# Scaled probabilities split in SBUF and transposed by DMA in the last stage

## The edit

For blocks 2 to 29, TensorE no longer transposes the float32 probabilities into PSUM, and ScalarE and VectorE no longer take the float16 halves out of that bank. Instead the halves are made from the probabilities in SBUF, in the step in which they become ready: ScalarE writes the high half after its exponentials and GpSimd's product, VectorE the low half at the end of its step, before it begins the next. Two DMA transposes then bring them to the layout of the product PV two steps later. Blocks 0, 1, 30 and 31 stay as they were. Some waits on loads are merged, so that several loads raise one semaphore.

```diff
--- before.py
+++ after.py
@@ -256,7 +256,7 @@
         cproj = raw1[:, 0:KI * D].bitcast(F16).rearrange("p (t k n) -> p t k n", t=2, k=KI)
 
         names = ["small", "late", "in0", "in1", "in2", "in3", "conv0", "conv1", "fc0", "fc1", "out0", "out1",
-                 "cproj0", "cproj1", "ctx", "wk", "wv", "wq", "wo"]
+                 "cproj0", "cproj1", "ctx_kv", "wq_wo"]
         landed = {n: sem(f"landed_{n}") for n in names}
         SMALL, LATE = 6, 7
         p_const = sem("p_const")
@@ -362,9 +362,9 @@
 
             sp.wait_ge(p_whi, PIECES)
             sp.wait_ge(p_wlo, PIECES)
-            sp.dma_start(ctx_raw, ctxT.rearrange(kn, p=P)).then_inc(landed["ctx"], 16)
-            sp.dma_start(wk_raw, Wk.rearrange(kn, p=P)).then_inc(landed["wk"], 16)
-            sp.dma_start(wv_raw, Wv.rearrange(kn, p=P)).then_inc(landed["wv"], 16)
+            sp.dma_start(ctx_raw, ctxT.rearrange(kn, p=P)).then_inc(landed["ctx_kv"], 16)
+            sp.dma_start(wk_raw, Wk.rearrange(kn, p=P)).then_inc(landed["ctx_kv"], 16)
+            sp.dma_start(wv_raw, Wv.rearrange(kn, p=P)).then_inc(landed["ctx_kv"], 16)
 
         def prep_pool(pool):
             pool.memset(mhalf[:, :], -0.5).then_inc(p_const, 1)
@@ -562,7 +562,7 @@
 
         def att_hi(act, n):
             name, dst, raw, scale = WEIGHTS[n]
-            act.wait_ge(landed[name], 16)
+            act.wait_ge(*((landed["ctx_kv"], 16 * 3) if n < 3 else (landed["wq_wo"], 16 * 2)))
             act.activation(dst[:, 0], raw, ACT.Copy, scale=scale).then_inc(p_whi, 1)
 
         def att_lo(dve, n):
@@ -638,14 +638,14 @@
             tile(B - 1, 1, x1_dram[0])
 
             kn = "(k p) n -> p k n"
-            sp.dma_start(wq_raw, WqT.rearrange(kn, p=P)).then_inc(landed["wq"], 16)
-            sp.dma_start(wo_raw, Wo.rearrange(kn, p=P)).then_inc(landed["wo"], 16)
+            sp.dma_start(wq_raw, WqT.rearrange(kn, p=P)).then_inc(landed["wq_wo"], 16)
+            sp.dma_start(wo_raw, Wo.rearrange(kn, p=P)).then_inc(landed["wq_wo"], 16)
             sp.wait_ge(x2t_stored, 16)
             sp.dma_start(xT[:, :, :, :], x2t_dram[0]).then_inc(x2t_landed[0], 16)
 
             sp.wait_ge(h_used, TILES)
             sp.dma_start(we_raw[:, :, :], We.rearrange(kn, p=P)).then_inc(w_landed["we"], 16)
-            sp.dma_start(wg_raw[:, :, :], Wg.rearrange(kn, p=P)).then_inc(w_landed["wg"], 16)
+            sp.dma_start(wg_raw[:, :, :], Wg.rearrange(kn, p=P)).then_inc(w_landed["we"], 16)
             sp.wait_ge(x1_done, SUBS * TILES)
             sp.dma_start(x1_dram[TILES - 1], xs[:, 1, :, :]).then_inc(x1_stored, 16)
 
@@ -880,9 +880,8 @@
             act.wait_ge(p_wlo, PIECES + 3)
             for n in (3, 4):
                 att_hi(act, n)
-            act.wait_ge(w_landed["we"], 16)
+            act.wait_ge(w_landed["we"], 16 * 2)
             act.activation(we_w[:, 0, :, :], we_raw[:, :, :], ACT.Copy, scale=W_SCALE).then_inc(c_hi, 1)
-            act.wait_ge(w_landed["wg"], 16)
             act.activation(wg_w[:, 0, :, :], wg_raw[:, :, :], ACT.Copy, scale=W_SCALE).then_inc(c_hi, 1)
             act.wait_ge(mt_lo, TILES * KD)
             for job, bd, n, scale in ((K_JOB, kbd, 0, K_SCALE / (W_SCALE * CTX_SCALE)),
@@ -1170,6 +1169,7 @@
         wg_raw = cb_("wg_raw", [P, KD, E])
         ex = cb_("ex", [P, 4, HEADS, KEYS])
         oh, seen = cb_("oh", [P, 2, E], BF16), cb_("seen", [P, E], BF16)
+        prhl = cb_("prhl", [P, 2, 2, PAIRS * P], F16)
 
         S_B, PT_B, PV_B, T3_B = bank[1:5]
         VW_BANK = (bank[0], bank[4], bank[5], bank[7])
@@ -1179,7 +1179,7 @@
         PV_SCALE = 1.0 / (PROB_SCALE * W_SCALE)
 
         x7_landed = sem("x7_landed")
-        w_landed = {n: sem(f"w_landed_{n}") for n in ("we", "wg", "be")}
+        w_landed = {n: sem(f"w_landed_{n}") for n in ("we", "be")}
         x1_landed = [sem(f"x1_landed{n}") for n in range(RING)]
         out_stored = [sem(f"out_stored{n}") for n in range(RING)]
         c_hi, c_lo, c_mask, c_ones = sem("c_hi"), sem("c_lo"), sem("c_mask"), sem("c_ones")
@@ -1187,6 +1187,8 @@
                                                            sem("rs3_done"), sem("xn3_done"))
         nm3_done, nb3_done = sem("nm3_done"), sem("nb3_done")
         pt_tr, pt_hi, pt_lo = sem("pt_tr"), sem("pt_hi"), sem("pt_lo")
+        ph_hi, ph_lo = sem("ph_hi"), sem("ph_lo")
+        pr_landed = [sem(f"pr_landed{n}") for n in range(2)]
         x3_hi, x3_lo = sem("x3_hi"), sem("x3_lo")
         t3_tr, t3_hi, t3_lo = sem("t3_tr"), sem("t3_hi"), sem("t3_lo")
         x3_landed = [sem(f"x3_landed{n}") for n in range(2)]
@@ -1213,6 +1215,16 @@
         def real(j):
 
             return 0 <= j < NSUB
+
+        FIRST_BY_DMA = 2
+
+        def probs_by_dma(v):
+
+            return FIRST_BY_DMA <= v < BY_DMA
+
+        def probs_count(v):
+
+            return v + 1 if v < BY_DMA else FIRST_BY_DMA + v - BY_DMA + 1
 
         def a_over(eng):
 
@@ -1242,6 +1254,13 @@
                     nx = z + RING
                     sp.dma_start(xr[:, z % RING, :], x1_dram[nx // SUBS, :, nx % SUBS, :])\
                       .then_inc(x1_landed[z % RING], 16)
+                w = n - PT_AT
+                if probs_by_dma(w):
+                    sp.wait_ge(ph_lo, w - FIRST_BY_DMA + 1)
+                    sp.wait_ge(pv_done, w - 1)
+                    for q in range(2):
+                        sp.dma_start(prT[:, w % 2, q, :, :], prhl[:, w % 2, q, :], transpose=True)\
+                          .then_inc(pr_landed[w % 2], 16)
                 if 0 <= v < BY_DMA:
                     sp.wait_ge(x3_lo, v + 1)
                     at_least(sp, we_done, v - 1)
@@ -1276,7 +1295,7 @@
 
             def probs_T(v):
                 pe.wait_ge(pr_done, v + 1)
-                at_least(pe, pt_lo, v)
+                at_least(pe, pt_lo, probs_count(v) - 1)
                 transpose4(PT_B, ex[:, v % 4, :, :].rearrange("p h n -> p (h n)"), pt_tr)
 
             def rows3_T(w):
@@ -1316,16 +1335,19 @@
                         .then_inc(s_done, 1)
                 if 0 <= s < B:
                     value_out(s)
-                if real(v) and real(s):
+                if real(v) and real(s) and not probs_by_dma(v):
                     probs_T(v)
                 if real(p):
                     if p == 0:
                         pe.wait_ge(p_evac, VW_JOB + PAIRS)
-                    pe.wait_ge(pt_lo, p + 1)
+                    if probs_by_dma(p):
+                        pe.wait_ge(pr_landed[p % 2], 32 * ((p - FIRST_BY_DMA) // 2 + 1))
+                    else:
+                        pe.wait_ge(pt_lo, probs_count(p))
                     at_least(pe, x2_done, p)
                     product3(pe, PV_B[:, :], pairs(prT[:, p % 2], vw_w[:, p // BSUBS], range(PAIRS)))\
                         .then_inc(pv_done, 1)
-                if real(v) and not real(s):
+                if real(v) and not real(s) and not probs_by_dma(v):
                     probs_T(v)
                 if w == BY_DMA - 1:
                     rows3_T(BY_DMA)
@@ -1353,8 +1375,14 @@
                 act.activation(vw_w[:, n // PAIRS, 0, n % PAIRS, :], VW_BANK[n % PAIRS][:, :],
                                ACT.Copy, scale=1.0 / V_SCALE).then_inc(p_hi, 1)
 
+            def probs_rows_hi(s):
+                act.wait_ge(pr_done, s + 1)
+                at_least(act, pr_landed[s % 2], 32 * ((s - FIRST_BY_DMA) // 2))
+                act.activation(prhl[:, s % 2, 0, :], ex[:, s % 4, :, :].rearrange("p h n -> p (h n)"), ACT.Copy,
+                               scale=PROB_SCALE).then_inc(ph_hi, 1)
+
             def probs_hi(v):
-                act.wait_ge(pt_tr, v + 1)
+                act.wait_ge(pt_tr, probs_count(v))
                 at_least(act, pv_done, v - 1)
                 act.activation(prT[:, v % 2, 0], PT_B[:, :].rearrange("p (k n) -> p k n", k=KD), ACT.Copy,
                                scale=PROB_SCALE).then_inc(pt_hi, 1)
@@ -1373,14 +1401,17 @@
                     act.wait_ge(gk_done, y + 1)
                     at_least(act, yb_done, y)
                     act.activation(gbe[:, :], be_row[:, :], ACT.Copy, scale=gf[:, :]).then_inc(gbe_done, 1)
-                if real(v) and not 0 <= s < B:
+                if real(v) and not 0 <= s < B and not probs_by_dma(v):
                     probs_hi(v)
                 if 0 <= s < B:
                     for c in range(2):
                         value_out_hi(PAIRS * s + c)
                 if real(s):
                     act.wait_ge(mx_done, s + 1)
-                    at_least(act, pt_tr, s - 3)
+                    if probs_by_dma(s - 4):
+                        act.wait_ge(ph_lo, s - 4 - FIRST_BY_DMA + 1)
+                    elif s >= 4:
+                        act.wait_ge(pt_tr, probs_count(s - 4))
                     at_least(act, ri_done, s - 1)
                     for h in range(HEADS):
                         e = act.activation(ex[:, s % 4, h, :], sc[:, s % 2, h, :], ACT.Exp, scale=-1.0,
@@ -1389,7 +1420,7 @@
```

(12 more changed lines are left out.)

## The computation

```python
scores = jnp.einsum('bhtd,bhTd->bhtT', q, k) * scale
scores = jnp.where(attention_mask[:, None, :, :], scores, -large_k)
probs = jax.nn.softmax(scores, axis=-1)
summed = jnp.einsum('bhtT,bhTd->bhtd', probs, v)
...
x = x + _L0_attn_ref(_layernorm(x, axis=-1), ...)
x = x + _L0_xattn_ref(_layernorm(x, axis=-1), ctx_1024, mask_BxSxS2_bk0, ...)
x = x + _L0_ffn_ref(_layernorm(x, axis=-1), L0_ffn_Wg, L0_ffn_We, L0_ffn_be)
```

## Baseline

| what | value |
|---|---|
| time, median of 3 runs | 1285.73 us (1282.56 to 1286.1) |
| the profiled execution | 1283.07 us, span 1281.0 us |
| TensorE busy, whole span | 1246.6 us (97%) |
| 1180 to 1215 us, of 35.00 us: TensorE, VectorE, ScalarE, GpSimd | 35.00, 24.66, 23.75, 27.79 us busy |
| TensorE's waits from 1030 to 1265 us | 2 of them, 2.2 us in all |
| granted TensorE clock from 1034 to 1250 us | 1.00 |
| VectorE low half, SBUF to SBUF in the mixer (L964), 128x512 | 1150 ns mean, 64 times |
| VectorE statistics of 128x512 of the last rows (L207, we_raw) | 684 ns mean, 4 times |
| VectorE low half of the last rows (L203) | 686 ns mean, 4 times |

### Its profile

One profiled execution on the slowest core, in us unless ns is written; L12 is line 12 of the kernel. 1 busy time (PEld: TensorE's weight loads), 2 busy tenths in 40 slices (PEclk: granted clock), 3 DMA queues, 4 the chain that ended last, 5 costly groups with the idle time before them and its releaser, 6 DMA issues.

```text
span 1281.0 us, 20161 instructions
## 1 busy us (share of the span) xinstructions
PE 1246.6 (97%) x6852; PEld 636.8 (50%) x6852; DVE 780.4 (61%) x1864; ACT 593.9 (46%) x1440; POOL 537.9 (42%) x509
## 2 busy tenths in 40 slices
PE   5999999999999999999999999999999899999997
PEld 1455455445545544554555455455554455545554
DVE  5866358536635853564475456447576677776776
ACT  5643235315323531542353154235337667676664
POOL 1424314414431441343144234314401588878774
PEclk9999999999999999999999999999999999999999
DMA  9700112113011211221121121113221244454332
GB/s 338 247 11 1 34 50 84 29 37 67 33 34 51 83 29 39 53 47 34 46 87 21 46 55 46 34 46 87 99 68 65 85 130 118 105 154 118 93 83 67
DMA packets 128004, 94.55 MB, mean 74 GB/s; under 512 B 105888, under 2 KB 106656, under 8 KB 123936
## 3 DMA queue, kind: packets, MB, share of 16 engines
q1 hardware_dynamic: 127040, 93.18, 25.4%
q10 hardware_dynamic: 864, 0.08, 0.0%
HBM read 44.48 MB, written 24.12 MB: 54 GB/s over the span
## 4 chain that ended last, share of the span: by engine, by line
PE 89%; DVE 5%; ACT 2%; issue 2%; DMA 1%; SPq 0%; POOL 0%; POOLq 0%; DVEq 0%; ACTq 0%
PE bank L70 29%; PE bank L72 28%; PE bank L71 28%; PE bank L714 1%; PE bank L1263 1%; ACT ex L1386 1%; DMA stage<-in_fc_wT_dram 1%; DVE in_w L1084 1%; PE bank L397 1%; PE bank L722 1%; DVE conv_fc_w L1482 0%; DVE out_w L484 0%; SPq L1249 0%; DVE work L925 0%; DVE xs L1554 0%
## 5 line engine op out<-in xcount | busy, mean ns | idle before, releaser
L70 PE MATMUL bank<-xT,in_w 128*128 128x512 f16 x512 | 194.2, 379 | 4.2 <-DVE work L925 2.4
L72 PE MATMUL bank<-xT,in_w 128*128 128x512 f16 x512 | 194.0, 379 | 0.0
L71 PE MATMUL bank<-xT,in_w 128*128 128x512 f16 x512 | 194.0, 379 | 0.0
L203 POOL TENSOR_TENSOR xn<-xn 128x512 f16<-128x512 f32 x60 | 69.3, 1160 | 156.4 <-ACT xn L199 156.4
L1105 POOL TENSOR_TENSOR hsum<-hsum,hh 128x512 f32<-128x512 f32 x48 | 61.1, 1272 | 164.6 <-DVE hh L960 164.6
L830 ACT ACTIVATE work<-bank 128x512 f16<-128x512 f32 x64 | 37.4, 584 | 160.5 <-PE bank L72 160.5
L852 ACT ACTIVATE hT<-hh 128x512 f16<-128x512 f32 x64 | 40.4, 632 | 142.6 <-DVE hh L960 142.6
L964 DVE SCALAR_TENSOR_TENSOR hT<-hh,hT 128x512 f16<-128x512 f32 x64 | 73.6, 1150 | 44.6 <-ACT hT L852 44.6
L196 ACT ACTIVATE xn<-xs,nb,rs 128x512 f32<-128x512 f32 x60 | 48.4, 807 | 104.9 <-DMA xT<-xn 77.8
L70 PE MATMUL bank<-hT,conv_fc_w 128*128 128x512 f16 x256 | 97.0, 379 | 0.0
L71 PE MATMUL bank<-hT,conv_fc_w 128*128 128x512 f16 x256 | 97.0, 379 | 0.0
(11 more groups left out here) (264 smaller groups left out, 3166.2 us busy)
## 6 DMA issues: line engine op xcount, KB each, us to landing
xs<-in_x_dram SPq DMA_DIRECT2D x8, 1024.0 KB, 5.6
x_scratch<-xs SPq DMA_DIRECT2D x8, 1024.0 KB, 3.9
out_dram<-xs SPq DMA_DIRECT2D x32, 256.0 KB, 2.3
x2t_scratch<-mT SPq DMA_DIRECT2D x7, 1024.0 KB, 3.9
xs<-x_scratch SPq DMA_DIRECT2D x24, 256.0 KB, 2.9
xT<-x2t_scratch SPq DMA_DIRECT2D x4, 1024.0 KB, 5.1
x2T_odd<-x2t_scratch SPq DMA_DIRECT2D x3, 1024.0 KB, 5.2
stage<-in_fc_wT_dram SPq DMA_DIRECT2D x2, 1024.0 KB, 9.5
```

What stands on the lines that cost most here:

```text
L70: pe.matmul(out, l_hi, r_hi, start=start and n == 0, stop=False)
L71: pe.matmul(out, l_hi, r_lo, start=False, stop=False)
L72: mm = pe.matmul(out, l_lo, r_hi, start=False, stop=stop and n == last)
L203: eng.tensor_tensor(xhl[:, s % 2, 1, :], xf[:, s % 2, :], xhl[:, s % 2, 0, :], ALU.subtract)\
```

## Expected

TensorE was taken to bound the last stage at 8.56 us a step, the change replacing this with a closed chain of about 8.9 us. 1285.7 + 9 + 5.5 = 1300 us, 1288 to 1314 us eight times in ten.

## On the chip

The kernel now needs 0.86% more time.

The changed kernel takes 1294.94 us (median of 5 runs, 1292.51 to 1296.92) against 1285.49 us in the same comparison: a ratio of 1.0086, interval 1.0071 to 1.01, so 0.9% slower. The profiled execution took 1293.55 us, against 1283.07 us before.

The account below looks back on a forecast made before the run.

Parts of the forecast that it names:

- The closed chain: Last stage's step: VectorE's low half waits for ScalarE's high half, which waits for GpSimd's product; the step becomes a closed chain.
- Its length: Plain step of the last stage: about 8.9 us, 0.34 us above the 8.56; over 26 full steps 9 us more.
- the 0.15 us: Hand-overs between engines in the last stage's chain: about 0.15 us a step, an estimate, bringing 8.86 us to 9.0.
- The 1.15 us feared for the low half: VectorE's low half in each step: if it takes the mixer's 1.15 us, not 0.69, the time is near 1312 us.
- The last blocks' normalisation: Eight last-stage steps: VectorE's statistics and low halves of the last rows add about 0.69 us each, 5.5 us in all.
- The gain that the prediction took for its strongest other side: Last stage: the chain has unseen slack, 0.44 us over 28 steps gives back 12.3 us, 1273 us; chance of faster 0.14.

## Looking back

### Why the prediction was right in its direction, near in its total by luck, and wrong in its parts

The change takes four transposes, 0.44 us, out of TensorE's step for 28 blocks, and it made the kernel 0.9% slower (1294.94 us, ratio 1.0086, interval 1.0071 to 1.01). The prediction was 1300 us, between 1288 and 1314 us, slower with a chance of 0.77.

**Main cause.** TensorE's gain appears in no plain step, because the split of the probabilities, made at the end of VectorE's step, closes a chain through VectorE, ScalarE and GpSimd, from one block round to the next, that is 8.51 us long, where the step was 8.56 us before. With TensorE's gain so cancelled, what decides is what the change adds elsewhere: 4.9 us at the stage's start and 7.5 us in the steps that also normalise the last four blocks, less 1.6 us from block 18 on, nearly all of it in one step (three differences of the profiled executions between the same instruction of blocks 0, 6, 18 and 31). With only blocks 18 to 29 by DMA and the first sixteen left on TensorE the loss vanished: 1284.12 us, ratio 0.9991 (0.9981 to 1.0002).

**The closed chain: right, and shown.** The prediction said that VectorE's low half waits for ScalarE's high half, which waits for GpSimd's product, and that this closes the step. When VectorE took its low half from the block before, with the same work and no such wait, plain steps fell from 8.51 to 8.12 us, TensorE's own pace, and VectorE waited 0.36 us for the scores again; with blocks 18 to 29 alone by DMA that made 1277.84 us, ratio 0.9959 (0.9946 to 0.9972). From block 18 to block 31 it took 106.2 us, 5.1 us less than before the change, close to the 5.3 us of twelve times 0.44.

**Its length: over-sized, the step that failed.** The prediction put the plain step at about 8.9 us, 0.34 us above the old one, and 9 us of loss over 26 steps. It measured 8.51 us, 0.05 us below. The sum was of 4.61 us from the first exponential to the end of GpSimd's product, 0.63 for the high half, 0.69 for the low half, 1.48 for finishing an earlier block (y), 1.45 for the scores and row maxima (sc and mx), 0.15 for hand-overs, less 0.2; these make 8.8 us, not 8.9. In the trace they are 4.38 (the row weights begin as the exponentials end), 0.70 with its two hand-overs, 0.61 from the low half's start to the next instruction's, 1.38 and 1.43, which is 8.50 us. No row stood behind the 0.15 us: the hand-overs to and from ScalarE's high half took 0.04 and 0.03 us, and VectorE's next instruction began 0.08 us before the end of the low half, which gives them back. The 1.15 us feared for the low half did not come either: it took 0.68 to 0.69 us in all 28 blocks.

**The last blocks' normalisation: right place, too small.** The prediction put 0.69 us for VectorE's extra work into eight steps, 5.5 us. Blocks 6 to 18 lost 7.5 us. The statistics cost 0.59 us in each of three steps, near the forecast, and 1.28 us in the step that has the variance too; but the low halves took up to 1.76 us where they took 0.69 before, as they now run beside GpSimd's addition of the bias. The trace shows both stretched, the bias from 1.27 to 1.72 us. The Trainium skill, SBUF — State Buffer, section "Who interferes with whom", states that a VectorE instruction with two inputs in SBUF contends with a GpSimd instruction that reads SBUF; the trace agrees, with 1.75 against 0.69 us for the same instruction. Four steps so became 10.18 to 10.22 us long. In the same steps the one DMA queue is full: three pairs of transposes of 2.5 us, a store, the wait for it and a load make 10.5 us from one round to the next. With VectorE's extra work moved behind the row maxima three of the steps with statistics fell back to 8.51 us, but two of those with low halves still took 9.80 and 10.89 us, where ScalarE waited 1.44 and 2.50 us for transposes in the queue, and the kernel took 1291.19 us, ratio 1.0063 (1.0047 to 1.008).

**The start: put at nothing, and not foreseen.** The forecast had no term for the start of the last stage; the trace shows 4.9 us lost there. The first transposes of probabilities stood in the queue behind a load that waits for the last evacuation of the value product. They were issued 8 us after their data were ready, TensorE stood idle for 7.25 us, and the granted clock from 1017 to 1034 us was 0.82, 1.00 before. With that load moved behind them TensorE waited 3.54 us there, for VectorE, and 2.9 of the 4.9 us came back in the profiled execution; the timed ratio, 1.0077 (1.006 to 1.0093), is not separate from the changed kernel's 1.0086.

**The gain that the prediction took for its strongest other side** (12.3 us, 1273 us) has two bars in its way. The first is the closed chain. The second is the queue: with the load moved, VectorE's part of the normalisation moved and its wait for the high half gone, plain steps were 8.12 us, but the kernel took 1286.27 us, ratio 1.0027 (1.0017 to 1.0037): ten steps in the stretch of the last blocks' normalisation took 93.1 us instead of 81.2, with ScalarE waiting 3.88 us for transposes in the queue. That the queue bounds that stretch is read from the traces; taking the transposes of the last blocks out of it was not tried. So the total came near by luck, by errors of opposite sign. The 14.5 us forecast held 9 us for plain steps, which were not lost; the 9.5 us measured (10.8 by the three differences of the profiled executions) come from 4.9 us at the start and 7.5 us in the stretch, where 0 and 5.5 us had been put, less what block 18 and later gave back.

### What to carry to other kernels

Before work is moved off the busiest engine, follow the moved work's waits once round the loop: a step placed at the end of another engine's fixed order, and waiting for two others, can close a chain that is as long as the step that it was to shorten. A queue that works in order has a round of its own; add up its transfers and its waits per step, and look at what stands ahead of the first new entry. Sum a chain from start to start of neighbouring instructions, not from durations.

### What the runs showed of the hardware that was not expected

- The same VectorE instruction (float32 and float16 inputs in SBUF, 128x512) took 0.69 us before the change and 1.75 us when it began while GpSimd's bias addition was running. Moved behind the row maxima, it took 1.18 us twice, begun during another GpSimd instruction of 128x512, and 0.68 and 0.69 us when it began in a gap of GpSimd's. The low half of the probabilities, which began 0.1 us before the bias addition, kept its 0.69 us, and the addition took 1.72 us instead of 1.27: in these rows the one that starts first goes on and the other ends later.
- A pair of transposes of 128x512 float16 held the DMA queue for 2.5 us in most rows. Two pairs, a store, the wait of 1.7 us for it and a load took 8.04 and 7.86 us a round in the changed kernel (1170.3 to 1186.2 us), just under TensorE's 8.12 us step. That would let a backlog go only slowly, which no run shows by itself: with VectorE's wait gone the steps to blocks 20 and 21, behind the last of the extra transposes, still took 9.48 and 9.37 us, and TensorE waited 1.18 and 1.08 us in them for the queue's transposes.
